# Local-attention stage: a new order of every engine's calls, another instruction for the MLP norm, and unread products in eleven gaps of TensorE

## The diff under test

- All five lists of the local stage (TensorE, DVE, ACT, POOL, DMA queue) are in a new order. The loop over K now runs over four (TensorE three) turns only; the first and last units are written out. In the new loop the MLP step of a turn stands one pair earlier (`down(K - 3)` where it was `down(K - 4)`).
- Each TensorE step is now told by its caller which semaphore frees its bank; the rules by unit number inside the steps go.
- `keep_busy` stands in eleven gaps with 59 products in all; the call near the end goes.
- `normalise`, the MLP norm, is a scalar_tensor_tensor (the root broadcast along the row) instead of a tensor_scalar with two per-partition scalars.

The arithmetic is otherwise the same. The diff, cut to TensorE's list, all eleven `keep_busy` calls, the norm and DVE's loop:

```diff
-            def keep_busy(n, bank=s_ps[:, 0, :]):
-
-                for i in range(n):
+            def keep_busy(n, bank, free=None, at=0):
+
+                released(free, at)
+                for _ in range(n):
                     nc.tensor.matmul(bank, layers[0].wqkv_high[:, 0:P], layers[0].wqkv_high[:, 0:S],
                                      start=True, stop=True)
 
-            def turn_tokens(n):
+            def released(free, at):
+
+                if free is not None:
+                    pe.wait_ge(free, at)
+
+            def turn_tokens(n, free=None, at=0):
                 if not 0 <= n < U:
                     return
                 l, j, s = unit(n)
+                released(free, at)
                 if l:
                     pe.wait_ge(mlp_added, n // NB - M // DEPTH + 1)
                 elif s == NB - 1:
                     pe.wait_ge(norm.done, NB * NORM_STEPS)
-
-                if n >= 4:
-                    pe.wait_ge(oT_ready, n - 3)
-                elif n >= 1:
-                    pe.wait_ge(hT_split, 2 * n)
                 nc.tensor.transpose(o_ps[:, 0:P], H[:, n % TILES, :], ident[:]).then_inc(x_turned, 1)
...
-            for K in PAIRS:
-                mix(2 * K - 4)
-                turn_queries(2 * K - 2)
-                if K == 1:
-                    keep_busy(4)
-                down(K - 4)
-                turn_keys(2 * K - 2)
-                turn_probs(2 * K - 3, 0)
-                turn_tokens(2 * K)
-                if K == 0:
-                    keep_busy(5)
-                project_values(2 * K - 1)
-                scores(2 * K - 2)
-                turn_probs(2 * K - 3, 1)
-                project_out(2 * K - 4)
-                project_queries(2 * K)
-                project_keys(2 * K)
-                if K == 0:
-                    keep_busy(18)
-                mix(2 * K - 3)
-                turn_normed(K - 3)
-                turn_probs(2 * K - 2, 0)
-                turn_tokens(2 * K + 1)
-                if K == 0:
-                    keep_busy(2)
-                project_out(2 * K - 3)
-                project_values(2 * K)
-                if K == 0:
-                    keep_busy(5)
-                hidden(K - 3, 0)
-                turn_keys(2 * K - 1)
-                turn_queries(2 * K - 1)
-                hidden(K - 3, 1)
-                turn_probs(2 * K - 2, 1)
-                project_queries(2 * K + 1)
-                hidden(K - 3, 2)
-                scores(2 * K - 1)
-                project_keys(2 * K + 1)
-                if K == 0:
-                    keep_busy(4)
...
+            turn_tokens(0)
+            keep_busy(3, s_ps[:, 0, :])
+            project_keys(0)
+            project_queries(0)
+            keep_busy(14, s_ps[:, 0, :])
+            project_values(0, q_sined, 1)
+            turn_tokens(1, hT_split, 2)
+            keep_busy(6, s_ps[:, 0, :])
+            project_queries(1, v_copied, 1)
+            turn_tokens(2, hT_split, 4)
+            project_keys(1, k_sined, 1)
+            keep_busy(4, s_ps[:, 0, :])
...
+            scores(0)
+            keep_busy(7, pt_ps[:])
+            turn_tokens(3, hT_split, 6)
+            project_queries(2, v_copied, 2)
+            project_keys(2, kT_ready, 1)
+            keep_busy(7, pt_ps[:])
...
+            project_values(4, q_sined, 5)
+            keep_busy(2, m_ps[:].rearrange("p g t -> p (g t)"))
+            project_out(1, h_added, 1)
+            turn_tokens(5, oT_ready, 2)
+            turn_queries(3, v_copied, 5)
+            keep_busy(2, s_ps[:, 0, :], biased_done, 24)
+            turn_keys(3, k_sined, 5)
+            turn_probs(2, 0, pt_copied, 4)
+            project_queries(5, qT_ready, 4)
+            scores(3, biased_done, 24)
+            turn_probs(2, 1, pt_copied, 5)
+            project_keys(5, kT_ready, 4)
+            mix(2, hT_split, 12)
+            turn_queries(4, q_sined, 6)
+            keep_busy(3, m_ps[:].rearrange("p g t -> p (g t)"))
+            turn_keys(4, k_sined, 6)
+            turn_tokens(6, oT_ready, 3)
...
+            for K in range(3, 6):
+                hidden(K - 3, 1, h_added, 2 * K - 2)
+                project_queries(2 * K + 1, qT_ready, 2 * K)
+                scores(2 * K - 1, biased_done, 16 * K - 8)
+                hidden(K - 3, 2, hid_ready, 3 * K - 8)
+                turn_probs(2 * K - 2, 1, pt_copied, 4 * K - 3)
+                project_keys(2 * K + 1, kT_ready, 2 * K)
+                mix(2 * K - 2, hT_split, 4 * K + 4)
+                down(K - 3, hid_ready, 3 * K - 7)
+                turn_queries(2 * K, q_sined, 2 * K + 2)
+                turn_keys(2 * K, k_sined, 2 * K + 2)
+                turn_tokens(2 * K + 2, oT_ready, 2 * K - 1)
+                project_values(2 * K + 1, qT_ready, 2 * K + 1)
+                turn_probs(2 * K - 1, 0, pt_copied, 4 * K - 2)
+                scores(2 * K, biased_done, 16 * K)
+                project_out(2 * K - 2, mlp_added, K - 2)
+                turn_probs(2 * K - 1, 1, pt_copied, 4 * K - 1)
+                project_queries(2 * K + 2, v_copied, 2 * K + 2)
+                project_keys(2 * K + 2, kT_ready, 2 * K + 1)
+                mix(2 * K - 1, hT_split, 4 * K + 6)
+                turn_probs(2 * K, 0, pt_copied, 4 * K)
+                project_values(2 * K + 2, q_sined, 2 * K + 3)
+                project_out(2 * K - 1, h_added, 2 * K - 1)
+                turn_tokens(2 * K + 3, oT_ready, 2 * K)
+                turn_normed(K - 2, hid_ready, 3 * K - 6)
+                turn_keys(2 * K + 1, k_sined, 2 * K + 3)
+                turn_queries(2 * K + 1, v_copied, 2 * K + 3)
+                hidden(K - 2, 0)
+            hidden(M - 5, 1, h_added, 10)
+            project_queries(U - 3, qT_ready, 12)
+            scores(U - 5, biased_done, 88)
+            hidden(M - 5, 2, hid_ready, 10)
+            project_keys(U - 3, kT_ready, 12)
+            turn_probs(U - 6, 1, pt_copied, 21)
+            keep_busy(4, o_ps[:], hT_split, 28)
+            down(M - 5, hid_ready, 11)
...
+            turn_probs(U - 4, 1, pt_copied, 25)
+            keep_busy(7, o_ps[:], hT_split, 32)
+            down(M - 4, hid_ready, 14)
+            turn_queries(U - 2, q_sined, 16)
+            mix(U - 4, hT_split, 32)
...
-                    ins = nc.vector.tensor_scalar(xs[:, r, i, :], XH[:, t + i, :], mv[:, r, i, 0:1],
-                                                  rn[:, n % 2, 2 * FH + i:2 * FH + i + 1], ALU.subtract, ALU.mult)
+                    ins = nc.vector.scalar_tensor_tensor(
+                        xs[:, r, i, :], XH[:, t + i, :], mv[:, r, i, 0:1],
+                        rn[:, n % 2, 2 * FH + i:2 * FH + i + 1].broadcast_to([P, D]), ALU.subtract, ALU.mult)
...
-            for K in PAIRS:
-                take_keys(2 * K - 3)
-                invert_norms(2 * K - 2, 4)
-                gated(K - 4, 0)
-                invert_norms(2 * K - 2, 5)
-                take_probs(2 * K - 4, 1)
-                gated(K - 4, 1)
-                invert_norms(2 * K - 2, 6)
-                statistics(K - 3)
-                invert_norms(2 * K - 2, 7)
-                sine_queries(2 * K - 1)
-                bias(2 * K - 3, 0)
-                sum_queries(2 * K - 1)
-                bias(2 * K - 3, 1)
-                gated(K - 4, 2)
-                invert_sums(2 * K - 3, 0)
-                invert_deviations(K - 3)
-                scale_keys(2 * K - 2)
-                sine_keys(2 * K - 1)
-                sum_keys(2 * K - 1)
-                add_mlp(K - 4)
-                invert_norms(2 * K - 1, 0)
-                take_keys(2 * K - 2)
-                invert_norms(2 * K - 1, 1)
-                invert_sums(2 * K - 3, 1)
-                invert_norms(2 * K - 1, 2)
-                take_probs(2 * K - 3, 0)
-                invert_norms(2 * K - 1, 3)
-                split_tokens(2 * K)
-                invert_norms(2 * K - 1, 4)
-                bias(2 * K - 2, 0)
-                invert_norms(2 * K - 1, 5)
-                take_probs(2 * K - 3, 1)
-                invert_norms(2 * K - 1, 6)
-                add_attention(2 * K - 4)
-                invert_norms(2 * K - 1, 7)
-                invert_sums(2 * K - 2, 0)
-                normalise(K - 3)
-                bias(2 * K - 2, 1)
-                sine_queries(2 * K)
-                sum_queries(2 * K)
-                sum_keys(2 * K)
-                sine_keys(2 * K)
-                invert_norms(2 * K, 0)
-                scale_keys(2 * K - 1)
-                invert_sums(2 * K - 2, 1)
-                invert_norms(2 * K, 1)
-                add_attention(2 * K - 3)
                 take_probs(2 * K - 2, 0)
...
+            for K in range(2, 6):
+                invert_norms(2 * K, 4)
                 take_probs(2 * K - 2, 0)
-                invert_norms(2 * K, 2)
-                split_tokens(2 * K + 1)
-                invert_norms(2 * K, 3)
+                invert_norms(2 * K, 5)
+                gated(K - 3, 0)
```

(270 more changed lines are left out.)

492 lines of the change are left out of this document (281 added, 211 removed).

## The computation

```python
x = x + attn(layernorm(x))        # global attention: 16 heads, 512 tokens, dim 128
x = x + ffn(layernorm(x))         # ffn = 2 local layers, below; x of the whole is (16, 512, 128) fp32
def _layer(x, wqkv, qs, ksc, wo, lg, lb, w1, b1, w2, b2):      # 8 heads of 64, window 64
    q, k, v = heads(split(shift_token(x) @ wqkv, 3))
    q, k = rotary_xpos(l2norm(q) * qs, l2norm(k) * ksc)
    x = x + local_attention(q, k, v) @ wo     # softmax over the own and the previous window
    h = shift_token(x)
    h = (h - mean(h)) / sqrt(var(h) + 1e-5) * lg + lb
    a, g = split(h @ w1 + b1, 2)
    return x + (a * gelu(g)) @ w2 + b2
```

## Baseline

| before | |
|---|---|
| median time | 461.93 us (461.92 to 463.41) |
| profiled execution, span of its slowest core | 459.9 us |
| the other cores' spans | 455.3 to 458.7 us |
| busy in the span: PE, DVE, ACT, POOL | 410.5, 355.0, 304.5, 160.1 us |
| 240 to 460 us: busy PE, DVE, ACT, POOL | 186.4, 188.1, 147.1, 138.9 us |
| granted TensorE clock, 240 to 460 us | 0.95 (whole span 0.978) |

### Profiler output for the unedited kernel

The page is one execution under the profiler, slowest core; times in us unless marked ns, Lnnn a source line. Parts: engine busy times, 40 slices in busy tenths (PEclk is TensorE's granted clock), DMA queues, the critical chain, the costliest instruction groups (busy, mean ns, idle before and its releaser), DMA issues. The chain is left out here.

```text
span 459.9 us, 10022 instructions; the slowest of 8 cores (455.3 to 459.9 us)
## 1 busy us (share of the span) xinstructions
PE 410.5 (89%) x3245; PEld 287.3 (62%) x3245; DVE 355.0 (77%) x1227; ACT 304.5 (66%) x824; POOL 160.1 (35%) x157
## 2 busy tenths in 40 slices
PE   1999989999999999999997877959898999799786
PEld 0356556666666676556574655747776777676675
DVE  4476678777777766688834998978999999789864
ACT  2577677666766856687631265857988889687741
POOL 0920024000000000000001577875878787569620
PEclk9999999999999999999999997988999999799999
DMA  7211222111101101111000011111010202010101
GB/s 207 67 45 37 79 61 61 29 41 45 35 28 47 47 15 33 47 46 48 25 0 25 21 27 24 31 30 31 19 29 21 54 8 55 5 42 9 25 17 36
DMA packets 21747, 17.83 MB, mean 39 GB/s; under 512 B 11028, under 2 KB 16064, under 8 KB 21696
## 3 DMA queue, kind: packets, MB, share of 16 engines
q1 hardware_dynamic: 21696, 17.19, 14.1%
HBM read 11.94 MB, written 0.59 MB: 27 GB/s over the span
## 5 line engine op out<-in xcount | busy, mean ns | idle before, releaser
L584 DVE CUSTOM_DVE_ANT_0 biased<-sc_ps,dist 128x512 f32<-128x512 f32 x128 | 83.8, 684 | 17.4 <-PE sc_ps L307 17.3
L495 ACT ACTIVATE prob<-biased,negmax 128x512 f32<-128x512 f32 x128 | 91.4, 719 | 2.8 <-DVE negmax L584 2.8
L525 ACT ACTIVATE PT<-pt_ps 128x512 f32<-128x512 f32 x64 | 37.9, 593 | 58.9 <-PE pt_ps L323 55.5
L323 PE MATMUL pt_ps<-ident,prob 128*128 128x128 f32 x512 | 68.5, 275 | 2.2 <-DVE PT L632 1.3
L323 PEld LDWEIGHTS pt_ps<-ident,prob 128*128 128x128 f32 x512 | 58.1, 140 | 15.0 <-issue 4.7
L632 DVE COPY PT<-pt_ps 128x512 f32<-128x512 f32 x64 | 44.1, 689 | 27.0 <-PE pt_ps L323 25.1
L954 POOL MEMSET w_kT<- 128x512 f32 x1 | 0.5, 527 | 177.6 <-POOLq L188 177.6
L1464 ACT ACTIVATE w_prob<-w_biased,w_negmax 128x128 f32<-128x128 f32 x128 | 49.8, 397 | 17.0 <-DVE w_negmax L1603 17.0
L344 PE MATMUL o_ps<-PT,V 128*64 128x512 f32 x256 | 59.9, 601 | 1.2 <-DVE PT L632 0.8
L1009 POOL TENSOR_TENSOR w_prob<-w_prob,w_rinv 128x512 f32<-128x512 f32 x32 | 36.3, 1133 | 38.3 <-DVE w_rinv L1612 38.3
L344 PEld LDWEIGHTS o_ps<-PT,V 128*64 128x64 f32 x256 | 16.4, 136 | 32.5 <-issue 21.0
(11 more groups left out here) (211 smaller groups left out, 988.2 us busy)
## 6 DMA issues: line engine op xcount, KB each, us to landing
Rs<-r_rows SPq DMA_DIRECT2D x32, 128.0 KB, 2.9
w_V_even<-w_V SPq DMA_DIRECT2D x28, 128.0 KB, 2.3
r_rows<-rinvT SPq DMA_DIRECT2D x64, 1.0 KB
l_rope<-in_c_rope_dram SPq DMA_DIRECT2D x2, 512.0 KB, 4.0
xnT<-in_L_ffn_wqkv_dram SPq DMA_DIRECT2D x3, 256.0 KB, 3.4
spare_third<-in_L_ffn_wqkv_dram SPq DMA_DIRECT2D x3, 256.0 KB, 3.3
l_w<-in_L_ffn_w_dram SPq DMA_DIRECT2D x2, 341.0 KB
X<-in_x_dram SPq DMA_DIRECT2D x2, 256.0 KB, 3.3
```

Of the source, the lines that this page charges most:

```text
L323: ins = nc.tensor.transpose(pt_ps[:, h, q * P:(q + 1) * P], prob[:, g % 2, NT * h + q, k * P:(k + 1) * P], ident[:])
L495: nc.scalar.activation(prob[:, g % 2, i, :], biased[:, n % BIASED, :], ACT.Exp, bias=negmax[:, n % 16:n % 16 + 1], scale=-1.0, accum_out=s ...
L525: nc.scalar.activation(PT[:, 0, n % PTN, :], pt_ps[:, 0, :], ACT.Copy).then_inc(pt_copied[0], 1)
L584: nc.vector.tensor_tensor_reduce(out=biased[:, n % BIASED, :], in0=sc_ps[:, n % SC_BANKS, :], in1=dist[:, c:c + S], scale=slope(head), sca ...
```

## Forecast, written ahead of the run

DVE was taken to set the pace in the even part of the local stage. Savings of 5 + 2 + 1 + 1 less 2.5 us made 6.5 us, so 455.4 us, range 448.5 to 461.5 us.

## On the chip

The edit cost 1.5% of the run time.

The changed kernel takes 467.26 us (median of four runs, 466.87 to 469.88) where before takes 461.93 us on the same chip (median of three, 461.92 to 463.41). The ratio estimated from the runs is 1.015, with a 95% interval of 1.0116 to 1.0184; the quotient of the two medians, 1.0115, lies at its lower end. The changed kernel is slower, by 1 to 2%.

The account below looks back on a forecast made before the run.

Parts of the forecast that it names:

- the change leaves DVE's work nearly as it is, so an even turn can't get much shorter: Even part of the local stage: DVE, busy 19.73 of 20 us, sets the pace; only idle time around it can be won.
- The clock's dips: 280 to 320 and 380 to 400 us, DVE idle 9.0 us: unread products and new orders close most, saving 5 us.
- new waits: Local stage: lists tied more closely, together with 18 more unread products, cost 2.5 us back.
- The token shift: DVE's 3.7 us of waiting for that DMA: `statistics` set further behind it saves 2 us.
- The norm: MLP norm on DVE: scalar_tensor_tensor no slower than 348 ns, without the odd 1067 ns, saves up to 1 us for 16.
- The end: From 440 us on, DVE idles 11 us or more, mostly the last MLP steps' chain; may get a microsecond shorter.
- The slower outcome that I had described, 465 us: Even turns: earlier MLP steps and unread products make half-microsecond holes over eight turns; slower by over 0.5% given 0.14.

## Review

### Why the prediction was wrong

The forecast was 455.4 us, 6.5 us faster than the 461.93 us of before; measured were 467.26 us, 5.3 us slower.

**The step that failed: "the change leaves DVE's work nearly as it is, so an even turn can't get much shorter"**, and with it, unsaid, not longer either. I took DVE's durations as fixed by its instructions and let the new order act on its idle time alone. The durations depend on what GpSimd runs beside them. DVE is the engine that bounds the local stage, and its busy time there went from 188.1 to 200.5 us although the work is the same. **This is the main cause**: the new order puts the MLP norm and the key scaling, whose inputs both lie in SBUF, and in other places the small tensor_scalar of the root, behind the start of GpSimd instructions, and each of them stands still until the GpSimd instruction under way is over. These three kinds make 10.9 of the 12.4 us. In one turn the pair of norms took 2.04 us instead of 1.33, one key scaling 1.75 us instead of 0.67 and one of the root's instructions 0.50 us instead of 0.18, 2.1 us in all; the turn went from 21.5 to 23.9 us. With only GpSimd's two cosine products moved behind its scaling of probabilities, and every other list as changed, that key scaling fell to 0.68 us and the turn to 22.2 us, and the median of the cores' spans lay 0.7 us above that of the kernel before on the same chip, where the whole change lay 5.2 us above.

The Trainium skill states this behaviour in "SBUF — State Buffer", section "Who interferes with whom": a DVE instruction with two SBUF inputs contends with a GpSimd instruction that reads SBUF, as does a tensor_scalar in a mode that uses both ports, and whichever comes second is blocked until the first has finished. The trace agrees: the key scaling that began 0.11 us behind a 1.31 us cosine product ended 0.55 us after it, and in before, where a key scaling began 0.16 us ahead of GpSimd's scaling of the probabilities, it took 0.65 us and GpSimd's instruction 1.40 us instead of 1.04. The page also says that a tensor_reduce never contends on trn2, and the sums of squares kept their 670 to 675 ns.

**The clock's dips: right in kind.** I expected most of the stretches at the lower TensorE clock to close, for 5 us. They closed (three stretches of 20 us went from 0.91, 0.83 and 0.91 to 1.00; one nearer the start stayed), and DVE's idle time in the stage fell by 7.0 us in all. Of idle time I had counted 5 us for the dips, 2 us for the token shift and 1 us at the end, less 2.5 us of new waits, 5.5 us; the norm's 1 us was busy time. Without the last 18 of the 59 unread products dips came back; the ratio to before was 1.022 instead of 1.015, but the intervals touch. So the sum on idle time came out 1.5 us low, and a term of 12.4 us of busy time was missing beside it. How much of this the new order gained and how much the products was not taken apart.

**The token shift: right in kind.** DVE's wait for it fell from 3.7 to 2.4 us, by 1.3 us, where I had counted 2 us.

**The norm: wrong in sign.** I gave the new form up to 1 us of gain, by its 348 ns and the odd 1067 ns. It cost 2.5 us, though not by its form: with the old tensor_scalar in the new order the pair took 1.92 us instead of 2.04, and with the new form alone in the old order the median was 352 ns. The 1067 ns was the sign I misread: I took it for an odd case of the form, and it was the same conflict with GpSimd, already there in before, where 7 of the 16 norms took 1.06 or 1.07 us and the mean was 658 ns, not 348.

**The end: about right.** I had counted 1 us. From the start of the sixth of the eight MLP steps to the end DVE idles 11.0 us instead of 12.4, 1.4 us less. That this stretch got 5.5 us shorter (37.8 us instead of 43.4) is for the rest less work: DVE is busy 26.8 us of it instead of 31.0, with 115 instructions instead of 136, as some stand earlier in the new order. From 440 us on DVE idled 10.5 us before, not the 11 us or more that I read, because the window reached past the end of the span.

**The slower outcome that I had described, 465 us**, had nearly the right time by luck, for another reason. I expected holes in the even turns, from the MLP steps one pair earlier and from the unread products. There are none: DVE is busy 19.84 of 20 us from 340 to 360 us. The turns got longer while they stayed full. The premise was wrong too: in the loops the MLP isn't earlier. `hidden(K - 3, 1)` stands beside `project_queries(2 * K + 1)` in both kernels, and `down` behind the same unit's `mix`; the other number in `down(K - 3)` comes from where the new loop cuts a turn.

What stays open: with the cosine products moved, DVE's busy time is still 7.8 us above that of before. The conflicts outside the four turns stayed, and in each turn another key scaling met GpSimd (1.34 us). How fast this order would be without them wasn't tried.

### What to carry to other kernels

When calls of DVE and GpSimd are put into a new order, list which DVE instructions read two tensors from SBUF, or are a tensor_scalar from SBUF to SBUF, and look at what GpSimd does beside them and which of the two starts first: their length isn't a constant. A spread between the median and the longest of one form (348 and 1067 ns here) pointed to such a conflict in the kernel before. Compare the busy time of the bounding engine before and after, not its idle time alone: a blocked instruction counts as busy. Compare turns by what stands beside what, and not by the numbers in the calls.

### What the runs showed of the hardware

- A DVE instruction held up by GpSimd pays the rest of the GpSimd instruction, whatever its own size: a tensor_scalar over 16 columns, 0.17 us alone, took up to 1.25 us.
- Whichever starts second pays. In before, GpSimd's scaling of the probabilities took 1.40 us instead of 1.04 the seven times that it began just behind a key scaling of DVE, and the key scaling kept its 0.65 us.
- GpSimd can pay in a run of its own too: cosine products that began beside a blocked DVE instruction took 1.31 to 1.74 us instead of 1.27 us.
- An operand broadcast along the row, as the root in the norm's new form, doesn't spare the conflict: the pair took 2.04 us where it met GpSimd.
- A kernel can run with a better clock, less idle time on its bounding engine, and still be slower by 1.5%.
